# A small feed-forward: half of its chunks expanded by four 32-row fp32 products, the other half repeated by SBUF-to-SBUF transfers

### What is the reference?

```python
def _L0_ffn_ref(x, Win, bin_, W1, b1, W2, b2, Wout, bout):
    s = jnp.einsum('btd,dm->btm', x, Win) + bin_          # 128 -> 64
    h = jax.nn.relu(s[..., None] * W1 + b1)               # 64 -> 64 x 16
    g = jnp.einsum('btmh,mh->btm', h, W2) + b2            # 64 x 16 -> 64
    out = jnp.einsum('btm,md->btd', g, Wout) + bout       # 64 -> 128
    return out
...
x = x + _L0_ffn_ref(layernorm(x), ...)
```

### What was edited?

Of the eight chunks of a group, the first four are expanded by four fp32 products of 32 rows each, side by side, straight from the shrunk values. For the other four, the SyncE queue issues four transfers that repeat eight rows sixteen times each, 256 KB a transfer, into one of two SBUF buffers; ScalarE reads these chunks from there. The bf16 split on VectorE and its selectors are gone. The columns of the shrinking weights are laid out anew, so that each 32-row quarter holds eight rows of either half. The first group is normalised on VectorE, the second on ScalarE, the others on GpSimd. The two reductions over partitions are made by transposes on TensorE and row reductions on VectorE. The order of the steps in each engine's program changes. The selector in the packed input shrinks from 128x1024 to 128x128 values.

```diff
             def turn(g):
-                pe.wait_ge(s_norm, g + 1)
+                if g == 0:
+                    pe.wait_ge(s_first, 1)
+                elif g == 1:
+                    pe.wait_ge(s_second, 1)
+                else:
+                    pe.wait_ge(s_norm, g - 1)
...
-            def expand(g, pair):
-                if pair == 0:
-                    pe.wait_ge(s_split, 4 * g + 4)
-                    if g == 0:
-                        pe.wait_ge(s_sel, 1)
-                after(pe, s_hid, NC * g + 2 * (pair - 2) + 2)
-                for n, part in enumerate((hi, mid, low)):
-                    for u in range(2):
-                        r = slice(M * u, M * u + M)
-                        mm = pe.matmul(EB[2 * (pair % 2) + u][:, :], lhsT=sb["f_sel"][r, 2 * pair + u, :],
-                                       rhs=part[r, g % 2, :], start=(n == 0), stop=(n == 2))
+            def expand(g):
+                pe.wait_ge(s_sT, g + 1)
+                after(pe, s_hid, NC * (g - 1) + NE if g else 0)
+                for a in range(NE):
+                    r = slice(32 * a, 32 * a + 32)
+                    mm = pe.matmul(EB[a][:, :], lhsT=sb["sel_e"][r, :], rhs=sT[r, g % 2, :], start=True, stop=True)
                 mm.then_inc(s_ex, 1)
...
+            def across(s):
+                for n, (first, width, src) in enumerate(((W_AT, len(WS), sb["wsum"]), (C_AT, 1, sb["amax"]))):
+                    if s == first:
+                        pe.wait_ge(s_sum, len(WS))
+                        if n:
+                            pe.wait_ge(s_cmax, NG + 1)
+                        after(pe, s_x, s - 7)
+                        pe.transpose(DB[0:width, 0:P], src[:], sb["ident"][:]).then_inc(s_row, 1)
+                    if s == first + 1:
+                        after(pe, s_x, s - 7)
+                        pe.wait_ge(s_spread, n + 1)
+                        pe.transpose(DB[:, 0:width], sb["q_row"][0:width, :], sb["ident"][0:width, 0:width]).then_inc(s_col, 1)
+
+            def across_read(s):
+                for n, first in enumerate((W_AT, C_AT)):
+                    if s == first:
+                        pe.wait_ge(s_one, n + 1)
+                    if s == first + 1:
+                        pe.wait_ge(s_cscale if n else s_scale, 1)
+
             def program(s):
-                turned, shrunk, wide, mixed, out = (at(s, n) for n in (1, 2, 4, 5, 7))
-                for half in range(2):
-                    for pair in (2 * half, 2 * half + 1):
-                        if wide is not None:
-                            expand(wide, pair)
-                    if half == 0 and turned is not None:
-                        turn(turned)
-                    if half == 1 and shrunk is not None:
-                        shrink(shrunk)
-                    if mixed is not None:
-                        gather(mixed, half)
+                turned, shrunk, wide, mixed, out = (at(s, n) for n in (1, 2, 3, 5, 7))
+                if turned is not None:
+                    turn(turned)
+                if mixed is not None:
+                    gather(mixed, 0)
+                if shrunk is not None:
+                    shrink(shrunk)
+                across(s)
+                if mixed is not None:
+                    gather(mixed, 1)
+                if wide is not None:
+                    expand(wide)
+                across_read(s)
                 if out is not None:
                     down(out)
...
+            def normalise_second():
+                for j in range(4):
+                    t = 4 + j
+                    ins = act.activation(xn[:, 1, j, :], x[:, t, :], ACT.Identity, bias=sb["nmr"][:, t:t + 1],
+                                         scale=sb["rstd"][:, t:t + 1])
+                ins.then_inc(s_second, 1)
+
             def relus(g):
                 after(act, s_gm, g - 1)
                 for c in range(NC):
-                    act.wait_ge(s_ex, NC // 2 * g + c // 2 + 1)
-                    act.activation(hid[:, g % 2, c, :], EB[c % 4][:, :], ACT.Relu, bias=sb["b_1"][:, c:c + 1],
+                    if c == 0:
+                        act.wait_ge(s_ex, g + 1)
+                    if c == NE:
+                        act.wait_ge(s_rows[g % 2], NE * 16 * (g // 2 + 1))
+                    src = EB[c][:, :] if c < NE else rows[g % 2][:, c - NE, :]
+                    act.activation(hid[:, g % 2, c, :], src, ACT.Relu, bias=sb["b_1"][:, c:c + 1],
                                    scale=sb["w_1"][:, c:c + 1]).then_inc(s_hid, 1)
...
+            def normalise_first():
+                for j in range(4):
+                    ins = dve.tensor_scalar(xn[:, 0, j, :], x[:, j, :], sb["mean"][:, j:j + 1], sb["rstd"][:, j:j + 1],
+                                            ALU.subtract, ALU.mult)
+                ins.then_inc(s_first, 1)
...
-                after(dve, s_split, 4 * (g - 2) + 2)
+                after(dve, s_ex, g - 1)
+                after(dve, s_rows[g % 2], NE * 16 * (g // 2))
                 dve.tensor_scalar(sT[:, g % 2, :], SB[:, :], sb["b_in"][:, 0:1], None, ALU.add).then_inc(s_sT, 1)
-
-            def split(g):
-                src = sT[:, g % 2, :]
-                dve.wait_ge(s_sT, g + 1)
-                after(dve, s_ex, NC // 2 * (g - 1))
-                after(dve, s_split, 4 * g)
-                dve.tensor_copy(hi[:, g % 2, :], src).then_inc(s_split, 1)
-                dve.wait_ge(s_split, 4 * g + 1)
-                dve.tensor_tensor(rest[:], src, hi[:, g % 2, :], ALU.subtract).then_inc(s_split, 1)
-                dve.wait_ge(s_split, 4 * g + 2)
-                dve.tensor_copy(mid[:, g % 2, :], rest[:]).then_inc(s_split, 1)
-                dve.wait_ge(s_split, 4 * g + 3)
-                dve.tensor_tensor(low[:, g % 2, :], rest[:], mid[:, g % 2, :], ALU.subtract).then_inc(s_split, 1)
...
+            def over_row(n, width, op):
+                dve.wait_ge(s_row, n + 1)
+                dve.tensor_reduce(out=sb["q_one"][0:width, n:n + 1], in_=DB[0:width, 0:P], axis=AX.X, op=op).then_inc(s_one, 1)
+                dve.wait_ge(s_one, n + 1)
+                dve.tensor_copy(sb["q_row"][0:width, :], sb["q_one"][0:width, n:n + 1].to_broadcast([width, P])
+                                ).then_inc(s_spread, 1)
...
             def beside(s):
-                if s == 0:
+                if s == 2:
                     dve.memset(sb["wsum"][:], 0.0)
                     dve.memset(sb["roundc"][:], ROUND)
                     dve.memset(sb["stat"][:], 0.0).then_inc(s_zero, 1)
                     dve.wait_ge(s_zero, 1)
-                if 1 <= s <= len(names):
-                    weight_sum(names[s - 1])
-                if 3 <= s < 3 + NG:
-                    ctx_max(s - 3)
-                if s == 10:
+                if 2 <= s < 2 + len(names):
+                    weight_sum(names[s - 2])
+                if 5 <= s < 5 + NG // 2:
+                    ctx_max(2 * s - 10)
+                    ctx_max(2 * s - 9)
+                if s == W_AT:
+                    over_row(0, len(WS), ALU.add)
+                if s == W_AT + 1:
                     weight_scales()
-                if 11 <= s < 11 + len(names):
-                    ternary(s - 11, names[s - 11])
-                if s == 4 + NG:
+                if W_AT + 2 <= s < W_AT + 2 + len(names):
+                    ternary(s - W_AT - 2, names[s - W_AT - 2])
+                if s == C_AT - 1:
                     dve.wait_ge(s_cmax, NG)
                     dve.tensor_reduce(out=sb["amax"][:], in_=sb["stat"][:], axis=AX.X, op=ALU.max).then_inc(s_cmax, 1)
-                if s == 7 + NG:
+                if s == C_AT:
+                    over_row(1, 1, ALU.max)
+                if s == C_AT + 1:
                     ctx_scale()
 
             def program(s):
-                for lag, do in ((6, copy_gT), (8, update), (3, copy_sT), (3, split), (1, copy_ht)):
+                ends = ((8, update), (6, copy_gT)) if s >= NG + 5 else ((6, copy_gT), (8, update))
+                for lag, do in ((3, copy_sT),) + ends + ((1, copy_ht),):
                     g = at(s, lag)
                     if g is not None:
                         do(g)
                 beside(s)
 
             names = list(WS)
...
-            dve.tensor_copy(sb["f_sel"], sb["sel_e"][:]).then_inc(s_sel, 1)
+            normalise_first()
...
             def add_bias(g):
-                pool.wait_ge(s_norm, g + 1)
+                if g == 0:
+                    pool.wait_ge(s_first, 1)
+                elif g == 1:
+                    pool.wait_ge(s_second, 1)
+                else:
+                    pool.wait_ge(s_norm, g - 1)
                 v = x[:, 4 * g:4 * g + 4, :]
                 pool.tensor_tensor(v, v, sb["b_out"][:].unsqueeze(1).to_broadcast([P, 4, DIM]), ALU.add).then_inc(s_base, 1)
 
+            for g in range(2, NG + 2):
+                if g < NG:
+                    normalise(g)
+                add_bias(g - 2)
+
```

(62 more changed lines are left out.)

### What does the profiler show before the change?

How to read it: one execution, slowest core, us unless ns; L and a number is a source line. 1 busy time by engine, 2 the same in 40 slices (tenths; PEclk the granted TensorE clock), 3 DMA queues, 4 the chain that set the end, 5 groups by cost and what they waited for, 6 DMA issues and landing times. The chain is left out here.

```text
span 1542.8 us, 44968 instructions
## 1 busy us (share of the span) xinstructions
PE 1369.2 (89%) x18394; PEld 915.6 (59%) x18450; DVE 1182.5 (77%) x2497; ACT 826.2 (54%) x1334; POOL 538.4 (35%) x629
## 2 busy tenths in 40 slices
PE   3999999999999869978999999966775687899998
PEld 1777777777777623334777777743652244566665
DVE  5788888988888768974888888864688785466564
ACT  2567666766555337744766756426663374333331
POOL 2255666552322086605644635300441002322100
PEclk9999999999999979998999999758997797999999
DMA  6102210101010000000000000000000001423523
GB/s 251 22 19 61 60 21 19 22 18 20 17 20 19 9 0 1 1 1 11 16 16 18 17 17 17 9 1 1 3 3 1 0 1 24 90 71 80 130 72 98
DMA packets 25532, 49.28 MB, mean 32 GB/s; under 512 B 7408, under 2 KB 8432, under 8 KB 24688
## 3 DMA queue, kind: packets, MB, share of 16 engines
q1 hardware_dynamic: 25328, 46.40, 12.5%
HBM read 29.59 MB, written 4.72 MB: 22 GB/s over the span
## 5 line engine op out<-in xcount | busy, mean ns | idle before, releaser
L510 DVE TENSOR_REDUCE sb_ring<-banks 128x16 f32<-128x1024 f32 x192 | 234.1, 1219 | 55.1 <-PE banks L256 33.6
L414 ACT ACTIVATE sb_ring<-banks 128x1024 f32<-128x1024 f32 x192 | 196.7, 1024 | 141.5 <-PE banks L280 138.3
L513 DVE TENSOR_TENSOR sb_ring<-banks,sb_ring 128x1024 f32<-128x1024 f32 x192 | 235.1, 1224 | 6.6
L304 PE MATMUL banks<-sb_ring 128*64 128x18 f32 x6144 | 219.4, 215 | 2.6 <-DVE sb_ring L525 2.6
L304 PEld LDWEIGHTS banks<-sb_ring 128*64 128x64 f32 x6144 | 201.0, 141 | 33.2 <-issue 33.1
L280 PE MATMUL banks<-sb_pack_first,sb_ring 128*128 128x128 f32 x1536 | 210.9, 281 | 3.3 <-ACT sb_ring L408 1.8
L280 PEld LDWEIGHTS banks<-sb_pack_first,sb_ring 128*128 128x128 f32 x1536 | 173.0, 143 | 51.8 <-issue 49.1
L672 POOL TENSOR_SCALAR sb_ring<-sb_x,sb_mean,sb_rstd 128x128 f32<-128x128 f32 x120 | 95.5, 800 | 212.9 <-PE banks L216 212.9
L256 PE MATMUL banks<-sb_G,sb_ring 32*64 32x256 f32 x3072 | 133.9, 405 | 6.4 <-DVE sb_ring L513 3.5
L1735 POOL TENSOR_SCALAR sb_ring<-sb_x,sb_mean,sb_rstd 128x128 f32<-128x128 f32 x56 | 45.6, 831 | 238.1 <-PE banks L1562 238.1
L756 POOL TENSOR_SCALAR sb_G<-sb_G 128x512 bf16<-128x512 f32 (+1 forms) x48 | 92.2, 1920 | 75.7 <-ACT sb_G L485 74.0
(11 more groups left out here) (275 smaller groups left out, 2668.1 us busy)
## 6 DMA issues: line engine op xcount, KB each, us to landing
sb_G<-scratch_comb SPq DMA_DIRECT2D x64, 256.0 KB, 5.7
sb_G<-sb_ring SPq DMA_DIRECT2D x736, 16.0 KB
sb_x<-in_x SPq DMA_DIRECT2D x8, 512.0 KB, 8.7
out_x<-sb_x SPq DMA_DIRECT2D x8, 512.0 KB
sb_G<-in_ctxT SPq DMA_DIRECT2D x4, 768.0 KB, 5.4
sb_G<-in_pack_early SPq DMA_DIRECT2D x1, 2688.0 KB, 16.2
sb_pack_rest<-in_pack_rest SPq DMA_DIRECT2D x1, 2399.5 KB, 21.4
scratch_comb<-sb_ring SPq DMA_DIRECT2D x8, 64.0 KB, 1.5
```

What stands on the lines that cost most here:

```text
L304: mm = pe.matmul(OB[h, 2 * VW * c:2 * VW * c + 2 * VW], lhsT=pt[:, t % 2, P * c + 64 * b:P * c + 64 * b + 64], rhs=vb[:, g % 2, j, b, c, : ...
L414: act.activation(pt[:, t % 2, :].rearrange("p (g n) -> p g n", g=2), sb["banks"][:, 4:6, :], ACT.Exp).then_inc(s_exp, 1)
L510: dve.tensor_reduce(out=nmx[:, t % 2, :].rearrange("p (g h) -> p g h", g=4), in_=scores, axis=AX.X, op=ALU.max).then_inc(s_max, 1)
L513: dve.tensor_tensor(heads(sx[:, t % 2, :]), scores, nmx[:, t % 2, :].rearrange("p (g h) -> p g h", g=4) .unsqueeze(3).to_broadcast([P, 4, ...
```

### How long did it take before?

| | before |
|---|---|
| time, median of 3 runs | 1541.17 us (1535.68 to 1542.11) |
| time of the profiled execution | 1544.58 us |
| its span | 1542.8 us |
| TensorE busy in the span | 1369.2 us (89%) |
| VectorE busy | 1182.5 us (77%) |
| ScalarE busy | 826.2 us (54%) |
| GpSimd busy | 538.4 us (35%) |
| granted TensorE clock, mean | 0.942 |

### Faster or slower?

The edit cost 4.0% of the run time.

The changed kernel takes 1597.4 us (median of 4 runs, 1595.99 to 1605.21), against 1538.4 us for the kernel before (1529.22 to 1542.11): a ratio of 1.0403, 95% interval 1.0343 to 1.0463. It is slower by 4%, where 1512 us was forecast, and it lies far above the range.

The account below looks back on a forecast made before the run. ScalarE was to bound the small feed-forward at 5.55 us a group, 5.9 with handovers. Gains of 21.8 (groups), 8 (fill) and perhaps 1 us (tail) gave 1541.2 - 31 = 1510, with some loss elsewhere 1512 us; range 1503 to 1527.

Parts of the forecast that it names:

- TensorE sets the pace before: In the small feed-forward, TensorE falls from 7.35 to 5.34 us a group: split products' 3.07 removed, fp32 products' 1.06 added.
- A group would take 5.9 us: In the small feed-forward, ScalarE's 5.55 us is the new floor, 5.9 with handovers; gain 15 x 1.45 = 21.8 us.
- The fill would shrink from 15.6 to 7.5 us: From the first normalisation on GpSimd to the first expansion, 15.6 us becomes an estimated 7.5: 8 us gained.
- 1 MB takes about 4.4 us: A group's new transfers write 1 MB at the last stage's 240 GB/s, staying below 5.9 us; two buffers hide the landing.
- The strongest way to the other side: Eight source partitions, read sixteen times each, feed the queues at half rate: 8.8 us a group, about 1555 us; slower 0.04.

### Why was the prediction wrong?

The main cause: the transfers read eight rows that lie on eight neighbouring partitions, and these can be read at 50 to 99 GB/s only. A group's 1.05 MB then needs 10.65 us, ScalarE waits 100.3 us in all for it, and the kernel takes 1597.4 us instead of 1538.4. With the eight rows on every fourth partition, and the weights and selector laid out to match, it takes 1516.2 us; with sixteen rows on every eighth partition, 1506.8 us.

The prediction, step by step:

- **TensorE sets the pace before, and loses two thirds of the split products' time.** Right. The four fp32 products side by side were priced at 1.06 us from the gather's shape and measured 1.14.
- **A group would take 5.9 us, from ScalarE's 5.55 and some handover.** Near. Where the transfers don't bind, a group takes 6.0 to 6.3 us: ScalarE's eight activations take 2.79 + 2.93 = 5.72 us, and in the steady groups it waits 0.69 us for TensorE.
- **The fill would shrink from 15.6 to 7.5 us.** Right, and a little low in gain: 6.55 us measured.
- **1 MB takes about 4.4 us, because the last stage of the kernel moves 240 GB/s, and two buffers hide the landing.** This step failed. The rate was borrowed from transfers that read DRAM, while these read SBUF, from few neighbouring partitions, at 99 GB/s, and 1.05 MB took 10.6 us. The window of the changed kernel at 611 to 631 us shows it: a DMA share of 0.48, not near 1, so the queue looks half idle while every group waits for it. Two buffers hide a latency, not a rate: with 10.6 us of transfer a group against 6 us of work, ScalarE waited in front of all sixteen groups, with both buffers in use.
- **The strongest way to the other side, given 4 in 100: half the rate, 8.8 us a group, 1555 us.** The right mechanism by name, eight partitions read many times. Its size was too small (99 GB/s and a start at 50, not 120) and its chance far too low: no row of the profile before showed a transfer of this shape near 1 MB a group, so there was no ground for a range that left it out.

The sum without the failed step was good: the kernel with sixteen spread rows came out at 0.979 of the kernel before, 31 us below it in medians, where 29 us was forecast. In part that is luck: between the two traces the stage itself became 26.6 us shorter (147.3 to 120.7), where the forecast put about 31 us on it, and the rest of the difference lies outside the stage.

Two things were varied, the place of the rows and their number. The place: with eight rows and a share of about one half, going from neighbours to every second and every fourth partition gave 10.65, 8.62 and 6.64 us a group and took the kernel from 1597.4 to 1546.8 and 1516.2 us. This is the larger effect, and it was changed by itself. The number: sixteen neighbours instead of eight took the share from 0.48 to 0.88 and the kernel to 1536.9 us, 60.5 us less. But sixteen neighbours also reach over twice as many partitions, so these 60.5 us are not the engines' alone. Eight rows on every second partition reach over 15 partitions, nearly as many, with half the share: they moved 123 GB/s against 132, and their kernel took 9.9 us longer than that with sixteen neighbours. So most of the 60.5 us goes with the wider reach, and about 10 us of it with the number of rows. Among widely spread rows, sixteen (every eighth) against eight (every fourth) were worth 9.4 us, in kernels that the transfers hold up little or not at all in many groups. Either cure alone brings the kernel back to or below the old time, and half of the engines alone does not make it slow.

The Trainium skill, in "SBUF — State Buffer", section "Door 1: The DMA port swizzle", states that DMA bandwidth depends on how many of 16 ports the partitions reach, that four neighbouring partitions share one, with the four 32 further on, and that a port gives about 27 GB/s. By that, eight rows that start at partition 8 of a quarter reach two ports, 54 GB/s as an estimate, and the trace shows 50 from 551 to 571 us; the four transfers of a group reach four ports together, 109 GB/s as an estimate, and it shows 99 from 611 to 631 us. Eight rows on every fourth partition reach eight ports, 218 GB/s as an estimate, and 147 to 175 GB/s was measured, at a share of 0.52. Sixteen neighbours and eight rows on every second partition both reach four ports a transfer and eight a group, and came close to each other, at 132 and 123 GB/s. The runs agree with the rule in order and roughly in size; that exactly groups of four count was not tested by itself, nor whether a group's transfers run one behind the other at first and side by side later. The Trainium skill, in "DMA: Bandwidth & Descriptors", section "Why a DMA increments its semaphore by 16 and not by 1", says that a copy is spread over the largest number of engines up to 16 that divides the outermost dimension of both sides. The traces agree: a share of 0.44 to 0.53 with 8 rows, 0.88 to 0.91 with 16.

One thing is left open. The stretch behind the stage is 850.8 us long in the trace before and 838.9 us in the trace after, though the change does not touch it, and it is 832.7 to 841.6 us in the traces of all five variants of the changed kernel. The one trace of the kernel before is of an execution that took 1544.6 us where the median is 1538.4, so a part of the 12 us can be its own. The granted clock differs too; in the stretch from 300 to 350 us behind the layer norm that follows the stage it was 0.50 before and 0.62 after:

```profile
991.00:1041.00 50.00, 37.96 (x307) 27.70 (x307) 34.11 (x99) 14.47 (x23) 7.68 (x4) 0.50 0.00 1
```

```profile
1054.00:1104.00 50.00, 34.86 (x238) 23.29 (x236) 37.12 (x126) 21.92 (x34) 3.84 (x2) 0.62 0.00 1
```

Whether that is the reason was not tried. Between the traces it hides some 12 us of a loss of 64.5 us, and it adds 9.2 us to the gain of the kernel with sixteen rows on every eighth partition.

### What carries over to other kernels?

Transfers that repeat a few SBUF rows moved the same bytes here at 99 to 185 GB/s, by where the rows lay and, less, by how many stood outermost: put the source rows apart (every fourth or eighth partition) and let sixteen of them lead, which the layout of the weights gave here for nothing. Price a new transfer by a row with the same kind of source and the same outer shape; if the profile has none, keep a wide range. A DMA share that stands still near one half while engines wait for transfers can be a saturated queue, as here, and not an idle one.

### What did the runs show of the hardware?

- Transfers with eight source rows, at a DMA share of about one half, moved 99 GB/s from neighbouring source partitions, 123 from every second and 147 to 175 from every fourth; a 2 KB packet took 159, 128 and 116 to 99 ns of engine time. In the first 20 us, while the first group's transfers ran, neighbours gave 50 GB/s and 288 ns.
- Transfers with sixteen source rows showed a share of 0.88 on neighbours and moved 132 GB/s; on rows eight apart, 0.91 and 185 GB/s. The share by itself says nothing of the rate.
- TensorE's granted clock fell while it waited for the transfers. In the changed kernel it had no product from 566 to 571 us, and from 571 to 575 us the clock stood at 0.50, the lower level of 1.2 GHz; over 571 to 591 us the mean was 0.67, with TensorE busy 5.31 of 20 us, against 1.00 in the same window of both kernels with spread rows:

```profile
566.00:571.00 5.00, 0.00 (x0) 0.00 (x0) 0.00 (x0) 0.00 (x0) 3.40 (x4) 0.55 0.47 53
571.00:575.00 4.00, 1.38 (x2) 0.50 (x2) 2.28 (x5) 2.38 (x4) 0.00 (x0) 0.50 0.49 75
```

From 571 to 611 us the gather's products (L854) took 980 ns each on average, against 603 ns with sixteen rows on every eighth partition. ScalarE was held up by the transfers in this stretch, so whether the slower products cost any time of their own is not shown.
